# The second layer's query, key and value products of the first batch placed between the first layer's last expert products, on three PSUM banks

## The edit

The second layer's projections leave `project(1)` and are issued one by one by `second(k)`. Those of the first batch (groups 0 and 1, k from 0 to 11) stand between `experts(11)` and `experts(15)` and just behind it on TensorE, and rotate over the banks 6, 7 and 1; to make room, `experts(11)` to `experts(15)` take two pairs of banks in turn in place of three. The four transposes are spread likewise. Group 2 and then group 3 follow after the last experts. ScalarE and VectorE get the matching order: `product_of_two` and `rest` of the first batch stand between the last `mixed`. SyncE sends the first unit's rows of KT and QT part by part: the high parts once all six tiles of the first batch have theirs, then the middle, then the low parts and s. What is computed is the same.

```diff
@@ -266,9 +266,10 @@
...
-                for g in range(0, G, 2):
-                    seq += [(g, "a"), (g, "b"), (g, "q"), (g, "v"), (g + 1, "a"), (g + 1, "b"), (g, "k"), (g, "s")]
-                    seq += [(g + 1, "q"), (g + 1, "v"), (g + 1, "k"), (g + 1, "s")]
+                seq += [(0, "a"), (0, "b"), (0, "q"), (0, "v"), (1, "a"), (1, "b"), (0, "k"), (0, "s")]
+                seq += [(1, "q"), (1, "v"), (1, "k"), (1, "s")]
+                for g in (2, 3):
+                    seq += [(g, x) for x in ("a", "b", "q", "v", "k", "s")]
             free, reads = {}, 0
...
@@ -289,7 +290,20 @@
 
         def proj_bank(l, k):
 
-            return (0, 2, 3, 6, 1)[k - 15] if l == 0 and k >= 15 else 2 + k % 6
+            if l:
+
+                return (6, 7, 1)[k % 3] if k < 12 else (4, 5, 6, 7, 2, 3)[k % 6]
+            return (0, 2, 3, 6, 1)[k - 15] if k >= 15 else 2 + k % 6
+
+        def second_free(k):
+
+            if k < 2:
+                return "f_mix", 9 * E0
+            if k == 2:
+                return "hT_copied1", 2
+            if k in (12, 13, 16, 17):
+                return "f_mix", (15 if k < 14 else 16) * E0
+            return freed[1][order[1][k - 3 if k < 12 else k - 5 if k < 16 else k - 6]]
 
         def part(l, i, k):
 
@@ -308,7 +322,7 @@
 
         slots, had = [], {}
         for n in range(T):
-            bank = (6, 2)[n % 2] if n < 4 else (4, 6, 2)[(n - 4) % 3]
+            bank = (6, 2)[n % 2] if n < 4 else (4, 6, 2)[(n - 4) % 3] if n < 11 else (4, 2)[n % 2]
             slots.append((bank, had.get(bank)))
             had[bank] = n
...
@@ -438,6 +452,16 @@
...
+                def second_operands():
+                    sp.dma_start(QT[7:P:8, 0, :], ZERO[:, :]).then_inc(s["qk_in_01"], 16)
+                    for name, cs in (("high_ready1", (0,)), ("mid_ready1", (1, 3, 4)), ("parts_ready1", (2, 5))):
+                        sp.wait_ge(s[name], 6)
+                        for c in cs:
+                            sp.dma_start(KT[c:P:8, 0, :], KP[0:2 * HD, (0, 1, 2, 0, 1, 0)[c], 0:S]).then_inc(s["qk_in_01"], 16)
+                            sp.dma_start(QT[c:P:8, 0, :], QP[0:2 * HD, (0, 0, 0, 1, 1, 2)[c], 0:S]).then_inc(s["qk_in_01"], 16)
+                    for a in range(2):
+                        sp.dma_start(KT[64 * a + 6:64 * a + 23:8, 0, :], SVP[a:a + 1, :, 0:S]).then_inc(s["qk_in_01"], 16)
+
...
@@ -480,7 +504,9 @@
                         sp.dma_start(W2[:, e, :, :], io["L1_ffn_W2"][e].rearrange("(c p) h -> p c h", p=P)).then_inc(s["experts_loaded"], 16)
                 if l == 0:
                     first_operands()
-                for u in range(1 - l, 3):
+                else:
+                    second_operands()
+                for u in range(1, 3):
                     operands(u)
                 maxima(0)
...
@@ -545,36 +571,51 @@
                 pe.wait_ge(s["ln_xhat"], G * l + g + 1)
                 if g >= 2:
                     pe.wait_ge(s[f"hT_copied{l}"], g - 1)
+                if l == 1 and g == 3:
+                    name, value = freed[1][1, "s"]
+                    pe.wait_ge(s[name], value)
                 for t in range(GT):
                     last = tr(PS[:, g % 2, P * t:P * t + P], XH[:, GT * g + t, :], IDF)
                 last.then_inc(s[f"hT_psum{l}"], 1)
...
+
+            def second(k):
+
+                g, x = order[1][k]
+                pe.wait_ge(s["hT_copied1"], g + 1)
+                name, value = second_free(k)
+                pe.wait_ge(s[name], value)
+                product(1, k, x, g)
...
@@ -995,24 +1036,44 @@
                 turn("n", 3)
                 experts(6)
                 gates(3)
-                for n in range(7, T):
+                for n in range(7, 11):
                     experts(n)
-                pe.wait_ge(s["f_mix"], E0 * T)
-
...
+
+                transpose_group(1, 0)
+                experts(11)
+                transpose_group(1, 1)
+                pe.wait_ge(s["temp_ready"], 2)
+                pe.wait_ge(s["wog_ready"], 2)
+                for k in (0, 1, 2):
+                    second(k)
+                experts(12)
+                second(3)
+                second(4)
+                experts(13)
+                for k in (5, 6, 7):
+                    second(k)
+                experts(14)
+                second(8)
+                second(9)
+                experts(15)
+                transpose_group(1, 2)
+                second(10)
+                second(11)
+                for k in range(12, 18):
+                    second(k)
+                transpose_group(1, 3)
+                for k in range(18, 24):
+                    second(k)
+                for k in range(18, 24):
+                    name, value = freed[1][order[1][k]]
+                    pe.wait_ge(s[name], value)
...
+            project()
+            attention(0)
+            heads()
+            attention(1)
...
@@ -1139,7 +1200,7 @@
                     A(part(l, i, 0), temp(l, i, TA) if i < 4 else KEPT[0][:, i - 4, :], ACT.Copy).then_inc(s["high_ready0"], 1)
                     return
                 g, x = tiles[1][i]
-                bank = 2 + place[1][g, x] % 6
+                bank = proj_bank(1, place[1][g, x])
                 act.wait_ge(s["proj_psum1"], place[1][g, x] + 1)
...
+            def keep_values(g):
+
+                k = place[1][g, "v"]
+                act.wait_ge(s["proj_psum1"], k + 1)
+                A(VV[:, GT * g:GT * g + GT, :, 0:2 * HD],
+                  PS[:, proj_bank(1, k), :].rearrange("p (t u c) -> p t u c", t=GT, u=PAIRS), ACT.Copy).then_inc(s["v_copied1"], 1)
+
+            def keep_factor(g):
+
+                k = place[1][g, "a"]
+                act.wait_ge(s["proj_psum1"], k + 1)
+                if g >= 2:
+                    name, value = freed[1][g - 2, "b"]
+                    act.wait_ge(s[name], value)
+                A(AS[:, g % 2, :], PS[:, proj_bank(1, k), :], ACT.Identity, bias=BAB[:, 0:1]).then_inc(s["a_copied1"], 1)
+
+            def second_project():
+                root(LN1, 0)
+                root(LN1, 1)
+                standardise(LN1, 0)
+                standardise(LN1, 1)
+                act.wait_ge(s["mod_final"], 2)
+                copy_hT(1, 0)
+                copy_hT(1, 1)
+                keep_factor(0)
+                high(1, 0)
+                root(LN1, 2)
+                keep_values(0)
+                middle(1, 0)
+                keep_factor(1)
+                standardise(LN1, 2)
+                high(1, 1)
+                high(1, 2)
+                middle(1, 1)
+                middle(1, 2)
+                high(1, 3)
+                keep_values(1)
+                middle(1, 3)
+                copy_hT(1, 2)
+                high(1, 4)
+                high(1, 5)
+                root(LN1, 3)
+                middle(1, 4)
+                middle(1, 5)
+                keep_factor(2)
+                standardise(LN1, 3)
+                high(1, 6)
+                keep_values(2)
+                copy_hT(1, 3)
+                high(1, 7)
+                middle(1, 6)
+                high(1, 8)
+                middle(1, 7)
+                keep_factor(3)
+                middle(1, 8)
+                high(1, 9)
+                keep_values(3)
+                middle(1, 9)
+                high(1, 10)
+                high(1, 11)
+                middle(1, 10)
+                middle(1, 11)
...
-            for l in range(2):
-                if l == 1:
-                    for g in range(G):
-                        root(LN1, g)
-                        if g:
-                            standardise(LN1, g - 1)
-                    standardise(LN1, G - 1)
-                    act.wait_ge(s["mod_final"], 2)
-                    for g in range(G):
-                        copy_hT(1, g)
-                project(l)
-                attention(l)
-                if l == 0:
-                    heads()
+            project()
+            attention(0)
+            heads()
+            second_project()
+            attention(1)
...
@@ -1499,13 +1592,42 @@
...
+            def rest(l, i):
+                dve.wait_ge(s[f"high_ready{l}"], i + 1)
+                if i >= 3:
+                    dve.wait_ge(s[f"parts_ready{l}"], i - 2)
...
+                g, x = tiles[1][i]
+                bank = proj_bank(1, place[1][g, x])
+                if x == "s":
+                    V.scalar_tensor_tensor(temp(l, i, TR), PS[0:H, bank, :], TEMP[0:H, 0:1], part(l, i, 0), ALU.mult, ALU.subtract)\
+                        .then_inc(s["rest_ready1"], 1)
+                else:
+                    bias = BCOL[:, 2:3] if x == "q" else BCOL[:, 0:1]
+                    V.scalar_tensor_tensor(temp(l, i, TR), PS[:, bank, :], bias, part(l, i, 0), ALU.add, ALU.subtract)\
+                        .then_inc(s["rest_ready1"], 1)
+                dve.wait_ge(s["rest_ready1"], i + 1)
+                dve.sem_inc(s["proj_read1"], 1)
+
```

(200 more changed lines are left out.)

## What the kernel has to compute

```python
gate = softmax(h2 @ Wg + bg, axis=-1)                          # end of layer 0: 8 experts
x = x + gb * (x' + einsum('btd,edf,bte->btf', h2, We, gate))
...
h = layernorm(x) * (1 + ca) + sa                               # layer 1
q, k, v = split(h @ Wq.T + bq), split(h @ Wk.T + bk), split(h @ Wv.T + bv)
q_stp, k3, v3 = q @ Wqs.T + bqs, k @ Wks.T + bks, v @ Wvs.T + bvs
cross_kv = cross(k3, v3)
scores = (einsum('bhqd,bhkd->bhqk', q, k) + einsum('bhqc,bhkc->bhqk', q_stp, cross_kv)) * temp
x = x + ga * (einsum('bhqk,bhkd->bhqd', softmax(scores), v) @ Wo.T + bo)
```

## Where the time went without the edit

| | |
|---|---|
| median of 3 runs | 1331.59 us (1329.46 to 1335.82) |
| the profiled execution | 1334.61 us, span 1332.8 us |
| busy share of the span | PE 86 %, DVE 80 %, ACT 65 %, GpSimd 22 % |

### One profiled run, no edit

The page is one execution under the profiler, slowest core; times in us unless marked ns, Lnnn a source line. Parts: engine busy times, 40 slices in busy tenths (PEclk is TensorE's granted clock), DMA queues, the critical chain, the costliest instruction groups (busy, mean ns, idle before and its releaser), DMA issues.

```text
span 1332.8 us, 20419 instructions
## 1 busy us (share of the span) xinstructions
PE 1151.7 (86%) x6774; PEld 609.9 (46%) x6774; DVE 1068.5 (80%) x2072; ACT 866.5 (65%) x1530; POOL 296.9 (22%) x402
## 2 busy tenths in 40 slices
PE   6588888898689895868888888889999999999997
PEld 3222232233567652311111111113777787787876
DVE  7688878867899758499999899984887777877786
ACT  6276666663222323528888888887776777877885
POOL 5545200004001010500000000230143233332323
PEclk9699999997889988959999999999998999999999
DMA  5111111102000000010101101000102112112120
GB/s 155 39 29 36 37 33 34 32 9 66 0 0 1 1 0 1 20 34 17 32 23 27 28 22 30 19 6 6 64 15 73 42 33 64 33 40 56 33 73 24
DMA packets 61377, 42.92 MB, mean 32 GB/s; under 512 B 41079, under 2 KB 50426, under 8 KB 59098
## 3 DMA queue, kind: packets, MB, share of 16 engines
q1 hardware_dynamic: 61274, 41.63, 12.5%
HBM read 23.83 MB, written 1.18 MB: 19 GB/s over the span
## 4 chain that ended last, share of the span: by engine, by line
PE 51%; DVE 21%; ACT 14%; issue 11%; SPq 1%; DMA 1%; POOL 0%; DVEq 0%; ACTq 0%; POOLq 0%
PE PS L689 14%; PE PS L663 6%; ACT PB L1232 6%; PE PS L1020 4%; PE PS L890 4%; PE PS L638 4%; PE PS L1022 4%; PE PS L1021 4%; DVE HML L1957 3%; ACT HMH L1427 3%; ACT XH L1424 2%; DVE X L1779 2%; DVE NMA L1591 2%; PE PS L569 2%; DVE PROD L1735 1%
## 5 line engine op out<-in xcount | busy, mean ns | idle before, releaser
L1232 ACT ACTIVATE PB<-PS 128x512 f32<-128x512 f32 x476 | 258.3, 595 | 50.4 <-PE PS L663 37.7
L1957 DVE TENSOR_TENSOR HML<-XH,HMH 128x512 fp32r<-128x512 f32 x256 | 198.9, 791 | 79.7 <-ACT HMH L1427 75.6
L689 PE MATMUL PS<-PB,VA 128*32 128x512 f32 (+3 forms) x1792 | 252.7, 562 | 0.0
L1424 ACT ACTIVATE XH<-PS,B 128x512 f32<-128x512 f32 x256 | 182.3, 712 | 39.9 <-PE PS L1022 38.0
L1237 ACT ACTIVATE PB<-PS 128x1024 f32<-128x1024 f32 (+1 forms) x192 | 149.6, 813 | 89.4 <-PE PS L673 88.8
L1427 ACT ACTIVATE HMH<-PS,B 128x512 fp32r<-128x512 f32 x256 | 183.6, 717 | 0.0
L1576 DVE TENSOR_REDUCE NMA<-PS 128x2 f32<-128x1024 f32 x128 | 156.8, 1225 | 31.5 <-PE PS L632 29.2
L2307 POOL TENSOR_TENSOR hT<-hT,HX 128x512 f32<-128x512 f32 x64 | 97.1, 1517 | 268.1 <-DVE HX L1966 267.9
L1576 DVE TENSOR_REDUCE NMB<-PS 128x2 f32<-128x1024 f32 x128 | 155.7, 1216 | 0.0
L1588 DVE CUSTOM_DVE_ANT_0 HX<-PS,CAUSAL 128x128 f32<-128x128 f32 (+3 forms) x256 | 115.5, 488 | 31.0 <-PE PS L638 29.0
L663 PE MATMUL PS<-QT,KT 64*128 64x512 bf16 x476 | 94.0, 387 | 47.8 <-ACT PB L1232 47.6
(11 more groups left out here) (308 smaller groups left out, 1817.3 us busy)
## 6 DMA issues: line engine op xcount, KB each, us to landing
PB<-chosen SPq DMA_DIRECT2D x16, 1024.0 KB, 4.9
KT<-KP SPq DMA_DIRECT2D x192, 32.0 KB, 2.0
QT<-QP SPq DMA_DIRECT2D x192, 32.0 KB, 2.0
hT<-OT SPq DMA_DIRECT2D x64, 32.0 KB
X<-in_L_attn_x SPq DMA_DIRECT2D x2, 512.0 KB, 5.1
CSV<-in_rope SPq DMA_DIRECT2D x1, 1024.0 KB, 7.5
QT<-ZERO SPq DMA_DIRECT2D x32, 32.0 KB, 2.1
QT<-NMT SPq DMA_DIRECT2D x64, 6.0 KB
```

Source lines behind the costliest of these rows:

```text
L689: last = mm(PS[c0:c0 + 32, 6 + l, q0:512], VA[:, v0:v0 + 32], PB[:, 2 * (j % 2) + half, a, q0:512], start=j == 0, stop=j == (3 if l == 0 a ...
L1232: A(PB[:, 2 * (j % 2) + half, a, :], PS[:, single_at["s", n, a] % 3, :], ACT.Exp).then_inc(s["exp_done1"], 1)
L1424: A(HMF[:, f, :], PS[:, 2 + f, :], ACT.Gelu_apprx_tanh, bias=B1[:, e, f:f + 1])
L1957: V.tensor_tensor(HML[:, at, :], HMF[:, f, :], HMH[:, at, :].bitcast(F32), ALU.subtract).then_inc(s["g_lo"], 1)
```

## Measured

Change in run time: -1.1%.

The changed kernel takes 1317.05 us (median of 4 runs, 1315.48 to 1322.06), the kernel before in the same runs 1333.7 us: a ratio of 0.9888, 95 % interval 0.9856 to 0.9919, that is 11 to 19 us less. The profiled execution took 1318.6 us, with a span of 1316.8 us.

What follows compares the result with a forecast made beforehand. VectorE was taken to bound 508 to 527 us, then a chain through projections and SyncE's issues. First maxima near 551 instead of 562.8 gave 12 us, less one or two for uncounted waits: 1320.5 us, range 1315.5 to 1327.

Steps and rivals of the forecast that it cites:

- the issues and the landing, 10.8 us: Before the first maxima: SyncE's 14 remaining issues (9.0 us) and the last rows' landing (1.85 us) come off the chain.
- the projections take sixteen microseconds of TensorE: After the last transposes at 531.47: the second layer's projections occupy TensorE for sixteen microseconds of the chain.
- half of TensorE's work goes into gaps between experts: Among the last expert products: half of TensorE's 16 us of projections moves into gaps between experts.
- VectorE pays 4.5 us and 2 to 3 us more: Ahead of the last statistics: six new VectorE pieces cost 4.5 us, banks and waits 2 to 3, moving them from 525.57 to 532.5.
- the first maxima would start near 551 us: Start of the attention: with the last `rest` near 550 us, the first maxima start near 551 instead of 562.8, 12 us sooner.
- all of it lies on the path: From the first maxima to the kernel's end: all 12 us count in total time, as the attention follows in order.
- The strongest way to the other side: VectorE's new pieces each wait some 2 us, six to eight times, giving the 12 us back: 1336 us; slower had 0.06.

## Afterwards

### Why the prediction was right in its time and wrong in two of its reasons

The main cause: in the kernel before, TensorE began the second layer's projections only after the transposes of all four groups, 26.3 us after VectorE had begun the second group's statistics. Of the 55.93 us from there to the first product for the row maxima it stood idle for 16.0 us, 12.5 us of them ahead of the projections and 3.5 us in the wait for the rows behind them. In the changed kernel the first batch's products need only the first two groups and begin after 8.1 us; TensorE is idle for 6.4 us, and the stretch takes 44.41 us. The runs divide the 11.5 us. With the first batch's products put back behind the last expert product, but still ahead of the last two groups' transposes, the stretch took 48.70 us: 7.2 us come without the places between the experts, and the places between the experts give 4.3 us more, with what VectorE pays for them already taken off. Sending the first unit's rows by part gives 0.16 us on top of the moved products (with that alone put back the stretch took 44.57 us) and 1.2 us by itself in the kernel before, so the shares do not simply add up.

Point by point:

- **That the issues and the landing, 10.8 us, were the part to be taken off the path** was wrong. This step read the chain of waits as if nothing ran beside it. In the kernel before the chain leaves TensorE when the first batch's last tile is split into its bf16 parts, then follows SyncE's issues; TensorE meanwhile went on with the second batch's products until 559.30, and VectorE's last step of their split (`rest`) ended at 560.91, 1.8 us ahead of the landing at 562.68. With only the sending by part added to the kernel before, the stretch shrank by 1.2 us (55.93 to 54.70 us), and the projections took the chain over.
- **That the projections take sixteen microseconds of TensorE** was mis-sized for the same reason: sixteen is what the chain shows of them. In the kernel before TensorE was busy with them from 533.20 to 559.30 without a gap, 26.1 us.
- **That half of TensorE's work goes into gaps between experts** was half right. Ten of the 24 products stand there, and the start of that work moved by 18.2 us (26.3 to 8.1 us after the start of the second group's statistics). But the gaps are worth 4.3 us; most of the gain, 7.2 of 11.5 us, came in the run that puts no product into them and has the first batch's products ahead of the last two groups' transposes.
- **That VectorE pays 4.5 us and 2 to 3 us more, so that the last statistics move by 7 us** held for the pieces and was low for the waits: the way from the second to the last statistics grew by 8.5 us, with six pieces of 0.75 us, 4.5 us in all, and some 4 us of waits of 0.2 to 1.45 us.
- **That the first maxima would start near 551 us** held: 548.42 in a trace that reached the change 2.9 us sooner, thus 551.3 on the clock of the trace before. It came from walking through the new order of all engines, the last group's products and VectorE's last step included. That walk used neither the 10.8 us nor the sixteen, which is why the sum survived. Part of the hit is luck: on that clock the last statistics came at 534.1, 1.6 us later than the 532.5 of the walk, and the way from there to the maxima took 17.2 us in place of 18.5.
- **That all of it lies on the path** held: the 11.5 us show in the end time, 0.9888 of before (0.9856 to 0.9919), or 11 to 19 us. In the two traces the end gained 4.5 us beyond the stretch, 2.9 us ahead of it and 1.6 us behind it, in work that is the same. The prediction has no term for these; they arise for the most part where TensorE's granted clock differed (0.50 against 0.99 in a window ahead of the stretch, 0.79 against 0.85 in one behind it). Whether such differences come with the change, single traces do not show.
- **The strongest way to the other side**, that each new piece of VectorE would wait some 2 us and 1336 us would result, did not come: up to the last statistics VectorE's longest wait was 1.45 us, and those of the new pieces themselves were 0.5 us at most.

### What to carry to other kernels

The chain of waits shows one path; before a piece of it is priced as gain, read from the timelines when each other engine that runs beside it ends, because what comes off can give no more than the distance to the next end (here the ends lay 1.8 us apart, and of 10.8 us 1.2 us came off). Work that needs only a part of the tokens should be ordered behind that part alone, ahead of the waits for the rest: this gave most of the gain, while an engine that was full had 8.5 us added to it. To size a change of order, walk all engines through the new order up to a common end, and compare runs between two landmarks that bracket the change.

### What the runs showed of the hardware

Work that is the same in all kernels reached the same point at quite different times: the second group's statistics started at 506.89 and 504.01 us in the traces before and after, and at 507.65, 501.76 and 503.82 us with the first unit's rows sent whole, with only the sending by part, and with the first batch's products behind the experts. One stretch shows TensorE's clock as one cause of such differences. Windows of the kernel before and of the changed one (the last three numbers are the granted clock, the DMA share and GB/s):

```profile
320.00:330.00 10.00, 10.00 (x20) 5.21 (x20) 7.10 (x3) 3.27 (x6) 4.59 (x6) 0.50 0.70 210
```

```profile
320.00:330.00 10.00, 10.00 (x41) 6.30 (x39) 8.21 (x5) 4.31 (x8) 6.99 (x6) 0.99 0.73 214
```

In the same part of the program the clock stood at 0.50, the 1.2 GHz level, in the one and at 0.99 in the other, and TensorE got through 20 products in place of 41; in both, TensorE had been busy for 4.83 of the 10 us ahead of it. By ScalarE's timelines the changed kernel is 0.3 us late ahead of this window (306.36 against 306.04 for the same activation) and 4.05 us early near its end (325.01 against 329.06); 2.9 us of that are left at the second group's statistics. The Trainium skill ("TensorE: Matmul & The Clock Gate", Part 1 on the clock gate) says that the number of products at the lower level varies from run to run of the same kernel; it says so of a kernel's start. These two traces, of kernels with the same work up to here, show such a difference in mid-kernel.

The window is not the only such place. The kernel with the rows sent whole had 0.96 in it, but 0.50 from 425 to 430 us, where the other four had 1.00, and was the last of the five at the second group's statistics. The one with only the sending by part had 1.00 from 450 to 470 us, where the others had 0.83 to 0.85, and was the first. Of the 1.6 us behind the first product for the maxima, 1.3 arise in such a place too. Windows of the kernel before and of the changed one, both 437.2 us behind that product:

```profile
1000.00:1010.00 10.00, 7.17 (x27) 5.71 (x26) 5.56 (x7) 3.27 (x6) 3.14 (x2) 0.79 0.28 107
```

```profile
985.60:995.60 10.00, 7.20 (x30) 5.62 (x29) 6.19 (x8) 4.42 (x8) 2.97 (x2) 0.85 0.26 104
```

Counted from that product, ScalarE's activations agree to 0.2 us ahead of these windows and are 1.3 us apart at their end; ScalarE's wait for TensorE in them is 6.71 us before and 5.56 us in the changed kernel. In the kernel with only the sending by part the clock was 0.72 there, and from the first product for the maxima to its end it took 769.8 us, as the kernel before 770.0 us; the three kernels with the moved products had 0.83 to 0.86 and took 768.1 to 768.8 us. A gain of a few us in the total time of this kernel can't be read from one run.
